# Moving the SBUF copies and early stores from ScalarE's DMA queue to SyncE's, and four transposes within a feed-forward block

## The diff under test

Three kinds of DMA that ScalarE issued (the store of an early tile of normalised rows, the stacked weights' copies, the stacked u's copies) are issued by SyncE instead, with the same waits ahead of them, on its queue and at these places of its program. On TensorE the four transposes of a tile of the next group stand ahead of the third part of the block's up projection, not behind it.

```diff
--- before.py
+++ after.py
@@ -744,6 +744,8 @@
                     w.wait_ge(S("norm_sum"), base + s)
                     wait_stored(l, "ffn", i)
                     load_shifted(A.square[:, 0, :], 2 * l + 1, i, S("early_in"))
+                    w.wait_ge(S("ln_normed"), base + i + 1)
+                    load(early_dram[l][i * P:(i + 1) * P, :], A.square[:, 1, :], S("early_store"))
                 for p in range(PAIRS):
                     if p == 0 and prepared_item(s, 2) is not None:
                         store_parts(l, prepared_item(s, 2), False)
@@ -828,14 +830,32 @@
             load_down(l, 4)
             load_down(l, 5)
 
+            def stack_weights():
+
+                w.wait_ge(S("ffn_weight_high"), HC * (l + 1))
+                to_h, to_l = Fm.down_h[FULL], Fm.down_l[FULL]
+                load(to_h[SHORT:P, :].bitcast(F32), to_h[0:SPARE, :].bitcast(F32), S("stacked"))
+                load(to_l[SHORT:2 * SHORT - SPARE, :].bitcast(F32), to_h[SPARE:SHORT, :].bitcast(F32), S("stacked"))
+
+            def stack_u(g):
+                q = (l * GROUPS + g) * HC + FULL
+                uT, low_u = turned_u(l, g, FULL), Fm.low_u[q % 2]
+                w.wait_ge(S("uT_low"), q + 1)
+                load(uT[SHORT:P, 0, :].bitcast(F32), low_u[0:SPARE, :].bitcast(F32), S("stacked"))
+                load(uT[SHORT:2 * SHORT - SPARE, 1, :].bitcast(F32), low_u[SPARE:SHORT, :].bitcast(F32), S("stacked"))
+
             for g in range(GROUPS):
                 for j in range(HC):
                     if 3 <= g * HC + j + 2 < BLOCKS:
                         load_slot(l, g * HC + j + 2)
                     if g == 0 and 6 <= j + 5 < HC:
                         load_down(l, j + 5)
+                    if g and j == 0:
+                        stack_u(g - 1)
                     if g and j == 2:
                         finish_group(g - 1)
+                    if (g, j) == (0, FULL):
+                        stack_weights()
                     if g + 1 < GROUPS and j in (0, 2, 4) and (g, j) > (0, 0):
                         ffn_load(l, (g + 1) * GROUP + j // 2 + 1)
                     if g + 2 < GROUPS and j == 9:
@@ -1301,12 +1321,12 @@
                         continue
                     up_first(l, g, j)
                     up_second(l, g, j)
+                    if g + 1 < GROUPS and j in (2, 4, 6, 8):
+                        w.wait_ge(S("s1"), step + g * HC + j + 1)
+                        turn_normalised(l, (g + 1) * GROUP + j // 2 - 1)
                     if l + 1 < DEPTH and (g, j) == (GROUPS - 1, 9):
                         turn_first_rows(l + 1)
                     up_third(l, g, j)
-                    if g + 1 < GROUPS and j in (2, 4, 6, 8):
-                        w.wait_ge(S("s1"), step + g * HC + j + 1)
-                        turn_normalised(l, (g + 1) * GROUP + j // 2 - 1)
                     if g and j == 1:
                         down(g - 1, FULL)
                     if j == 2:
@@ -1365,26 +1385,6 @@
             n, Fm = hid_rows(j), ffns[l]
             w.wait_ge(S("ffn_weight_low"), HC * l + j + 1)
             copy(Fm.down_h[j][0:n, :], Fm.down_raw[j][0:n, :]).then_inc(S("ffn_weight_high"), 1)
-
-        def store_early(l, i):
-            w.wait_ge(S("ln_normed"), l * TILES + i + 1)
-            e.dma_start(early_dram[l][i * P:(i + 1) * P, :], attends[l].square[:, 1, :]).then_inc(S("early_store"), 16)
-
-        def stack_weights(l):
-
-            to_h, to_l = ffns[l].down_h[FULL], ffns[l].down_l[FULL]
-            w.wait_ge(S("ffn_weight_high"), HC * (l + 1))
-            e.dma_start(to_h[SHORT:P, :].bitcast(F32), to_h[0:SPARE, :].bitcast(F32)).then_inc(S("stacked"), 16)
-            e.dma_start(to_l[SHORT:2 * SHORT - SPARE, :].bitcast(F32),
-                        to_h[SPARE:SHORT, :].bitcast(F32)).then_inc(S("stacked"), 16)
-
-        def stack_u(l, g):
-            q = (l * GROUPS + g) * HC + FULL
-            uT, low_u = turned_u(l, g, FULL), ffns[l].low_u[q % 2]
-            w.wait_ge(S("uT_low"), q + 1)
-            e.dma_start(uT[SHORT:P, 0, :].bitcast(F32), low_u[0:SPARE, :].bitcast(F32)).then_inc(S("stacked"), 16)
-            e.dma_start(uT[SHORT:2 * SHORT - SPARE, 1, :].bitcast(F32),
-                        low_u[SPARE:SHORT, :].bitcast(F32)).then_inc(S("stacked"), 16)
 
         def round_sums(l, j):
 
@@ -1605,8 +1605,6 @@
                     if d and 1 <= s <= TILES:
                         split_q(s - 1)
                         split_k(s - 1)
-                    if d and early_tile(s) is not None:
-                        store_early(l, early_tile(s))
                     if (s, d) == (1, 1):
                         keep_v(1)
                     if prepared_item(s, 1) is not None:
@@ -1678,12 +1676,8 @@
                     if (g, j) == (0, 0):
                         continue
                     keep_first(l, g, j)
-                    if g and j == 0:
-                        stack_u(l, g - 1)
                     if g == 0:
                         down_split_finish(l, j)
-                        if j == FULL:
-                            stack_weights(l)
                         if j + 1 < HC:
                             down_split_begin(l, j + 1)
                     if g + 1 < GROUPS and j in (2, 4, 6, 8):
```

## The program it belongs to

```python
def _layer(x, wqkv, qs, ksc, wo, lg, lb, w1, b1, w2, b2):
    ...
    x = x + o @ wo
    h = shift_token(x)
    mu = h.mean(-1, keepdims=True)
    var = h.var(-1, keepdims=True)
    h = (h - mu) / jnp.sqrt(var + 1e-05) * lg + lb
    h = h @ w1 + b1                     # 512 -> 2 x 1365
    a, g = jnp.split(h, 2, axis=-1)
    h = a * jax.nn.gelu(g, approximate=False)
    x = x + h @ w2 + b2                 # 1365 -> 512
    return x
```

## Baseline

| what | us |
|---|---|
| median of 3 runs | 2939.89 (2939.65 to 2944.92) |
| the profiled execution, its own time | 2944.92 |
| its span | 2943.1 |
| TensorE busy (matmul) | 2886.3 (98%) |
| VectorE busy | 2071.1 (70%) |
| ScalarE busy | 1339.7 (46%) |
| GpSimd busy | 1340.4 (46%) |
| SyncE's DMA queue, share of 16 engines | 51.3% |
| ScalarE's DMA queue, share of 16 engines | 0.5% |

### One profiled run, no edit

How to read it: one execution, slowest core, us unless ns; L and a number is a source line. 1 busy time by engine, 2 the same in 40 slices (tenths; PEclk the granted TensorE clock), 3 DMA queues, 4 the chain that set the end, 5 groups by cost and what they waited for, 6 DMA issues and landing times. The chain is left out here.

```text
span 2943.1 us, 53004 instructions
## 1 busy us (share of the span) xinstructions
PE 2886.3 (98%) x20256; PEld 2533.5 (86%) x20256; DVE 2071.1 (70%) x4135; ACT 1339.7 (46%) x2807; POOL 1340.4 (46%) x1406
## 2 busy tenths in 40 slices
PE   9999999999999899999999999999999899999999
PEld 7887878788888899999898887878888799999998
DVE  8977777766667566666657777777676667666665
ACT  7865556565553222222225555655564222222222
POOL 7857677777532111122204677776662222222221
PEclk9999999999999999999999999999999999999999
DMA  6752233322167577777673223332127677777775
GB/s 221 234 185 95 94 115 103 106 91 79 37 224 279 207 277 261 267 260 257 249 301 118 100 91 108 108 115 90 57 77 282 236 260 269 277 291 270 275 277 190
DMA packets 184480, 547.01 MB, mean 186 GB/s; under 512 B 26262, under 2 KB 82074, under 8 KB 161700
## 3 DMA queue, kind: packets, MB, share of 16 engines
q1 hardware_dynamic: 181332, 538.68, 51.3%
q10 hardware_dynamic: 2896, 4.95, 0.5%
HBM read 447.11 MB, written 93.70 MB: 184 GB/s over the span
## 5 line engine op out<-in xcount | busy, mean ns | idle before, releaser
L1221 PE MATMUL quad<-fhT_f,slot_f 128*128 128x256 f32 (+1 forms) x2088 | 592.3, 284 | 0.2 <-DVE sums_f L2061 0.2
L1222 PE MATMUL quad<-fhT_f,slot_f 128*128 128x256 f32 (+1 forms) x2088 | 590.4, 283 | 0.0
L1223 PE MATMUL quad<-fhT_f,slot_f 128*128 128x256 f32 (+1 forms) x2088 | 590.1, 283 | 0.0
L1221 PEld LDWEIGHTS quad<-fhT_f,slot_f 128*128 128x128 f32 (+1 forms) x2088 | 393.4, 188 | 1.6 <-DVE sums_f L2061 0.8
L1222 PEld LDWEIGHTS quad<-fhT_f,slot_f 128*128 128x128 f32 (+1 forms) x2088 | 393.4, 188 | 0.0
L1223 PEld LDWEIGHTS quad<-fhT_f,slot_f 128*128 128x128 f32 (+1 forms) x2088 | 393.3, 188 | 0.0
L2169 POOL TENSOR_SCALAR stats<-stats 128x1 f32<-128x1 f32 x64 | 43.5, 680 | 730.6 <-DVE stats L2024 729.9
L1662 ACT ACTIVATE gate_f_raw<-gate_f_raw,bias_f 128x512 f32<-128x512 f32 (+1 forms) x176 | 126.8, 720 | 535.9 <-DVE gate_f_raw L2084 535.9
L1528 ACT ACTIVATE lprob<-lprob,small 128x384 f32<-128x384 f32 (+2 forms) x512 | 288.5, 565 | 179.0 <-DVE small L1885 179.0
L2286 POOL TENSOR_TENSOR turned_qk<-with_cos,with_sin 128x256 f32<-128x256 f32 x252 | 186.9, 763 | 339.1 <-DVE with_sin L1909 243.5
L975 PE MATMUL bank_pair<-wqkv_h,hT 128*128 128x512 f32 x992 | 318.6, 402 | 0.0
(11 more groups left out here) (296 smaller groups left out, 7369.2 us busy)
## 6 DMA issues: line engine op xcount, KB each, us to landing
slot_f<-parts SPq DMA_DIRECT2D x160, 1792.0 KB, 7.7
slot_f<-parts SPq DMA_DIRECT2D x16, 1190.0 KB, 5.2
s_in<-stream SPq DMA_DIRECT2D x128, 128.0 KB, 2.7
s_res<-stream SPq DMA_DIRECT2D x64, 256.0 KB, 2.8
stream<-a_out SPq DMA_DIRECT2D x64, 256.0 KB, 2.0
res_f<-stream SPq DMA_DIRECT2D x63, 256.0 KB, 7.3
h_in_f<-stream SPq DMA_DIRECT2D x112, 128.0 KB, 6.7
parts<-part_high SPq DMA_DIRECT2D x20, 512.0 KB, 2.6
```

What stands on the lines that cost most here:

```text
L1221: e.matmul(bank[0:n, :], high, row_high, start=c == 0, stop=False)
L1222: e.matmul(bank[0:n, :], high, row_low, start=False, stop=False)
L1223: ins = e.matmul(bank[0:n, :], low, row_high, start=False, stop=c == 1)
```

## A guess before measuring

TensorE was taken to bound the kernel, busy 2886.3 of 2943.1 us. Two stacking waits with their clock loss, 2 x (12.4 + 2.3) = 29.4, and perhaps a third of 3.2, gave 31 us off: 2909 us, range 2902 to 2926.

## Measured

The kernel now needs 1.5% more time.

The changed kernel takes 2984.9 us (median of 4 runs, 2982.37 to 2986.47), against 2939.77 us before. It is slower by 1.5%: the ratio is 1.0149, with an interval from 1.0132 to 1.0167. That is 45 us more where 31 us less was predicted.

The account below looks back on a forecast made before the run.

Parts of the forecast that it names:

- the early stores cost nothing: Four stores per layer on SyncE: they block it for one step while its loads run two steps ahead; booked as nothing.
- The sum: Total predicted gain: 2 x (12.4 + 2.3) = 29.4 us, with the third wait of 3.2 us possibly going too; 31 us off.
- moving the transposes costs nothing: TensorE, ahead of the third product: same number of transposes, their copy 1.7 us ahead of the next first product; booked nothing.
- TensorE's two waits of 12.4 us for the stacked u go: Down projection's stacked last block, first group of either layer: waits of 12.4 and 12.5 us vanish, or all but 1 us.
- the estimate: One engine at 22 GB/s moves 284 KB in 12.9 us from 939.3, landing at 952 to 954; TensorE needs it at 953.3.
- The reading of the cause of that wait: Traffic falling from 357 to 36 GB/s: one of sixteen engines carries the 43-row copies alone, the second queue served last.
- The rival named: Copy of u behind a slot lands later in all 14 groups, 4 us wait each, 56 us: 2968 us; slower 0.05.
- Half speed after a stop: After each long stacking wait, clock granted 0.50 until about 970.3: 4.7 us of work at half speed, 2.3 us lost.

## Looking back

### Why the prediction was wrong

**The main cause of the loss.** The changed kernel took 2984.9 us where 2939.8 were measured before and 2909 were predicted. Each part of the change, put into the kernel before alone, gave +52.3 us (the early stores on SyncE), +7.7 (the transposes) and -15.0 (the copies within SBUF on SyncE): 45.0 in sum, and the whole change cost 45.1. The cause of the loss is one semaphore wait in SyncE's program, executed once for each of the eight early tiles. To store an early normalised tile, SyncE waits until that tile is normalised, and this stands ahead of the part stores and of the load of the next raw weights. SyncE issues in order, so these come late: in the step looked at, SyncE issues nothing for 14 us, and the raw load goes out at 487.34 us, where the kernel before had it out at 471.13. GpSimd, also in order, sits on the sum of those weights (88.1 us of such waits in the trace, 14.4 before) ahead of the scaling of probabilities, and TensorE stops for these: 37.1 us in 8 stops, one per early tile. With that wait alone put into the kernel before, and no transfer moved, it took 2989.9 us, 50.1 us more. With the wait and the store moved to the end of the step the changed kernel took 2944.6 us, 40 us less, and the stops for GpSimd were gone; some 13 us of the store's cost stayed, 7.8 of them a new wait of TensorE, while ScalarE waits longer for the store to land (46.5 us in place of 26.4).

**That the early stores cost nothing, as SyncE is blocked for one step only in a stage whose loads run two steps ahead: this step failed.** It is true of the attention's own inputs, loaded two steps ahead. It is not true of everything in that program: the raw weights are loaded one step before their use, and between their load and the one before lie two stores that must land. Its slack was small: in the step looked at, GpSimd of the kernel before began on these weights at 476.27 us, 5.1 us after their load was issued, and in four of the early steps it already waited for them, 0.4 to 1.6 us each (14.4 us in all steps together). A load that goes out 16 us late can't be hidden in that; GpSimd's row of waits was not looked at. The sum gave 0 to a term that measured 52.3 us with the early stores moved alone.

**That moving the transposes costs nothing, as their number stays: wrong, by a small term.** The argument looked at the copy out of PSUM behind the transposes (at 1200.74 us, 1.7 us ahead of its user) and left out the wait that moves with them ahead of the third product: on ScalarE's copy of the first product. Where the wait shows, that copy is queued behind the split of the previous block's u; this is so in block 2 of most groups and in block 8 of the first. The changed kernel shows 10.9 us in 14 waits, and with the transposes moved alone the kernel took 2946.8 us, 7.7 us more.

**That TensorE's two waits of 12.4 us for the stacked u go, or all but 1 us in each layer, for 31 us in all: right in direction, half in size.** With the stacking copies alone moved, TensorE's wait fell from 28.0 us in 3 times to 9.5 in 2, and the kernel took 2924.0 us, 15.0 us less, where 31 were predicted. Two things were mis-sized. The copies land later than reckoned: in the changed kernel u is issued at 972.92 us and TensorE starts on it at 984.34, 11.4 us later, where the estimate allowed at most 8. That estimate had one engine carry only the copies and its share of one slot; in the trace the rows of u begin to move only at 978.4, 5.5 us after the issue, with SyncE's earlier transfers ahead of them in the queue, and take until 983.2. And the profiled run of before, at 2944.9 us, was 5 us above the median of its kernel, so not all of its 28.0 us was there to be saved in the median: in three other kernels that left these copies as they were the wait was 23.2 to 25.1 us.

**The reading of the cause of that wait held in one half.** The prediction took the fall of the traffic from 357 to 36 GB/s, with TensorE idle, as one engine at work alone, with the second queue served last. One engine it was: in the last 1.2 us of the copy the packets take 6.2% of sixteen engines. But ScalarE's queue was not served last; one row of 2 KB took turns with one packet of 14 KB of a weight slot, 0.62 us per row in place of 0.08. Cut into 32 rows and a rest and left on ScalarE's queue, the copies made the wait 3.0 us and the kernel 2915.4 us, 24.3 us less. So the change of queue was a half remedy, and the change of shape alone a better one.

**The rival named was the wrong one.** As the way to a slower kernel the prediction named copies of u that land late in all 14 groups, at 2968 us. In the trace of the changed kernel only two groups wait, 8.0 us in all. The kernel was slower by a part of the change that was put at nothing.

**The clock.** Half speed after a stop was counted as a gain for the two long stacking waits (2.3 us each); the eight new stops bring a loss of the same kind: after the stop at 501 us the granted clock is 0.50 and returns to 1.00 some 4 us later. TensorE's busy time rose by 13.8 us for the same matmuls, about a third of the 39.1 us by which the span grew.

### What to carry to other kernels

A DMA moved to another engine's program brings its wait along, and the price is not the transfer but all that stands behind the wait in that program: list those transfers and find the one with the least slack, by the waits that the trace already shows for it and by the time from its issue to its first use. Ask the same of a block moved on TensorE, whose own waits move with it. When a small copy lands late beside heavy traffic, look at its shape before its queue: for the copies of 43 and 42 rows here, cutting each in two gained 24.3 us and the other queue 15.0. No run here had both, nor the cut copies with the early stores left on ScalarE's queue and the rest of the change.

### What the runs showed of the hardware

A copy of 43 rows of 2 KB, 86 KB, was issued at 946.12 us in traffic of 279 to 357 GB/s, and the semaphore of the stacked copies (the weights' had been issued from 939.25 on) let TensorE go at 965.67, 19.5 us later. Cut into 32 + 11 rows it all but ceased to be waited for (3.0 us in the whole kernel). On the same queue as the weight slots, uncut, it was 11.4 us. The DMA rows do not name engines; that one carried it is read from the share of 6.2%, a sixteenth, with SyncE's queue empty.

Two queues on one engine took turns by packets and not by bytes: one of 2 KB (0.08 us) for one of 14 KB (0.54 us) from 960.3 to 963.4 us. Eight stops of 5.0 us on average on TensorE cost more than their length: with the early store moved alone, TensorE's busy time for the same matmuls was 2896.8 us instead of 2886.3.
